# DVE's slot work at the chunk edges of one attention, and the place of POOL's power in another

## What was changed

In the first attention DVE's two lists (`turns`, `waiting`) are no longer emptied at the end of a chunk but carried into the first slot of the next, behind its scan; an entry of `waiting` now carries its chunk. The routing is cut into `routing_scores`, `routing_choice` and `routing_shares`, which for chunks 2 and 3 run in slots (0, 0), (0, 1) and (0, 2); behind the last chunk they run one after the other, and in the mixture's first part (`b == BATCH`) as before. CT moves from slot (0, 3) to (1, 0). In the second attention POOL's `rstd` stands before the normalisation of slot (2, 0) instead of (2, 1).

```diff
-        ... (0, 3): ["CT"] * late,
-        (1, 0): ["P1.0"] if post else ["IM"], ...
+        ... (0, 3): [],
+        (1, 0): ["CT"] * late + ["P1.0"] if post else ["IM"], ...
...
                 elif event == "GTT":
                     dve.wait_ge(done, before[bank] + n)
-                    routing()
+                    if b == BATCH:
+                        routing_scores()
+                        routing_choice()
+                        routing_shares()
...
-            def routing():
+            route_at = [0]
+
+            def routing_scores():
...
                 for t in range(NT):
                     seen = vec.mark(nc.vector.max(top[:, t, :], sel[:, t, :]))
-                hold(dve, vec.sem, seen)
+                route_at[0] = seen
+
+            def routing_choice():
+
+                e, score, sel, rest, w = route
+                hold(dve, vec.sem, route_at[0])
                 for t in range(NT):
                     seen = vec.mark(nc.vector.match_replace(rest[:, t, :], top[:, t, :], sel[:, t, :], -3.0e38))
                 dve.wait_ge(vec.sem, seen)
                 seen = vec.mark(nc.vector.tensor_tensor(w[:], sel[:], rest[:], ALU.not_equal))
                 dve.wait_ge(vec.sem, seen)
-                seen = vec.mark(nc.vector.tensor_tensor(w[:], w[:], score[:], ALU.mult))
-                dve.wait_ge(vec.sem, seen)
+                route_at[0] = vec.mark(nc.vector.tensor_tensor(w[:], w[:], score[:], ALU.mult))
+
+            def routing_shares():
+
+                e, score, sel, rest, w = route
+                dve.wait_ge(vec.sem, route_at[0])
                 seen = vec.mark(nc.vector.tensor_reduce(norm[0][:], w[:], AX.X, ALU.add))
...
-                waiting, turns = [], []
+                waiting, turns = carried
                 for g in range(GROUPS):
                     for i in range(GH):
...
                         for args in turns:
                             turn_out(*args)
-                        for event in waiting:
-                            use(event, b, uses, before)
-                        waiting = slots[g, i]
+                        for args in waiting:
+                            use(*args)
+                        if b > 1 and g == 0:
+                            if i == 0:
+                                routing_scores()
+                            elif i == 1:
+                                routing_choice()
+                            elif i == 2:
+                                routing_shares()
+                        waiting = [(event, b, uses, before) for event in slots[g, i]]
...
-                for args in turns:
-                    turn_out(*args)
-                for event in waiting:
-                    use(event, b, uses, before)
-
+                carried[:] = [waiting, turns]
+
+            carried = [[], []]
             chunks_each(body)
+            waiting, turns = carried
+            for args in turns:
+                turn_out(*args)
+            for args in waiting:
+                use(*args)
+            routing_scores()
+            routing_choice()
+            routing_shares()
             recip(BATCH - 1, GROUPS - 1, 1)
...
-                        if post and (g, i) == (2, 1):
+                        if post and (g, i) == (2, 0):
                             rstd(pool, b + 3 * BATCH, rstd_out)
```

More of the change, by code:

```diff
@@ L103, in layer0_slots @@
     return {
-        (0, 0): ["P0.0"] * post, (0, 1): ["P0.1"] * post + ["K1.0"], (0, 2): ["K1.1"] + ["IM"] * post, (0, 3): ["CT"] * late,
-        (1, 0): ["P1.0"] if post else ["IM"], (1, 1): ["P1.1"] * post + ["K2.0"], (1, 2): ["K2.1", "V0", "V1"],
+        (0, 0): ["P0.0"] * post, (0, 1): ["P0.1"] * post + ["K1.0"], (0, 2): ["K1.1"] + ["IM"] * post, (0, 3): [],
+        (1, 0): ["CT"] * late + ["P1.0"] if post else ["IM"], (1, 1): ["P1.1"] * post + ["K2.0"], (1, 2): ["K2.1", "V0", "V1"],
         (1, 3): ["VR"] + ["W0"] * post,
```

## What the kernel has to compute

```python
x = x + xattn0(layernorm(x), ctx)      # 16 heads of 64, 150 + 4 keys, LoRA on q, k, v, o
x = x + ffn0(layernorm(x), ...)        # 16 experts, 8 chosen, and a shared one
x = x + xattn1(layernorm(x), ctx)      # 16 heads of 8, 154 keys, then a two-layer MLP
x = x + ffn1(layernorm(x), ...)        # 8 experts, threshold gates
# routing of ffn0, for every token
scores = sigmoid(x @ gate_w.T)
sel_scores = scores + expert_bias
inds = top_k(sel_scores, 8)
selected = scores[inds] / scores[inds].sum() * 2.826
# layernorm
(x - mean(x)) / sqrt(var(x) + 1e-5)
```

## The kernel as it stood

| | before |
|---|---|
| time, median of 3 (lowest to highest) | 876.35 us (868.69 to 876.68) |
| profiled execution, time | 870.49 us |
| profiled execution, span | 867.9 us |
| PE busy | 774.7 us (89%) |
| DVE busy | 596.4 us (69%) |
| ACT busy | 536.1 us (62%) |
| POOL busy | 448.7 us (52%) |
| PE share of the chain that ended last | 51% |
| mean granted clock of TensorE | 0.954 |

### Its profile

How to read it: one execution, slowest core, us unless ns; L and a number is a source line. 1 busy time by engine, 2 the same in 40 slices (tenths; PEclk the granted TensorE clock), 3 DMA queues, 4 the chain that set the end, 5 groups by cost and what they waited for, 6 DMA issues and landing times.

```text
span 867.9 us, 14374 instructions
## 1 busy us (share of the span) xinstructions
PE 774.7 (89%) x4169; PEld 576.4 (66%) x4169; DVE 596.4 (69%) x1455; ACT 536.1 (62%) x1653; POOL 448.7 (52%) x553
## 2 busy tenths in 40 slices
PE   9899998998998988999978778878877889999997
PEld 7776675676675766777757555555545566878785
DVE  2566767767574767786856767777747986868785
ACT  1456655645553745555568666757546657878785
POOL 0345443543433955666679575755544434545462
PEclk8889999999999999999987999999899998999999
DMA  9500000200000243333500000000000011222020
GB/s 213 183 1 2 1 1 1 99 1 1 4 1 1 99 131 101 102 119 121 242 2 1 1 2 0 0 1 2 0 1 2 0 51 51 73 68 76 34 66 25
DMA packets 18779, 40.72 MB, mean 47 GB/s; under 512 B 2656, under 2 KB 9056, under 8 KB 18336
## 3 DMA queue, kind: packets, MB, share of 16 engines
q1 hardware_dynamic: 16688, 36.81, 12.9%
q10 hardware_dynamic: 2032, 3.20, 1.5%
HBM read 38.76 MB, written 1.25 MB: 46 GB/s over the span
## 4 chain that ended last, share of the span: by engine, by line
PE 51%; DVE 16%; POOL 13%; issue 11%; ACT 7%; POOLq 1%; DVEq 0%; ACTq 0%
POOL h_lo L1396 6%; PE psum L491 6%; PE psum L493 6%; PE psum L492 6%; PE psum L1031 3%; PE psum L1068 3%; PE psum L2087 3%; POOL probs L1557 3%; PE psum L2088 3%; PE psum L2089 3%; PE psum L1121 2%; PE psum L1047 2%; PE psum L1039 2%; ACT probs L1683 2%; PE psum L922 2%
## 5 line engine op out<-in xcount | busy, mean ns | idle before, releaser
L1683 ACT ACTIVATE probs<-psum,neg_max 128x154 f32<-128x154 f32 x256 | 96.8, 405 | 42.7 <-DVE neg_max L1762 42.6
L1396 POOL TENSOR_TENSOR h_lo<-h,h_hi 128x512 fp32r<-128x512 f32 x68 | 87.8, 1292 | 48.5 <-ACT h_hi L1339 48.3
L668 ACT ACTIVATE probs<-psum,neg_max 128x150 f32<-128x150 f32 x256 | 94.8, 392 | 25.0 <-DVE neg_max L789 25.0
L2225 POOL TENSOR_TENSOR h_lo<-h,h_hi 128x512 fp32r<-128x512 f32 x48 | 63.7, 1327 | 72.1 <-ACT h_hi L2176 72.1
L2318 DVE TENSOR_TENSOR h<-psum,shares 128x512 f32<-128x512 f32 x96 | 65.5, 688 | 28.5 <-ACT psum L2166 27.5
L2166 ACT ACTIVATE psum<-psum,b_cols 128x512 f32<-128x512 f32 x96 | 63.3, 660 | 14.6 <-PE psum L493 12.6
L541 POOL TENSOR_TENSOR rests<-probs,rden 128x88 f32<-128x88 f32 x64 | 21.4, 334 | 98.3 <-DVE rden L817 98.1
L543 POOL TENSOR_TENSOR probs<-probs,rden 128x512 f32<-128x512 f32 x64 | 66.6, 1041 | 0.0
L1557 POOL TENSOR_TENSOR probs<-probs,rden 128x512 f32<-128x512 f32 x64 | 66.6, 1040 | 0.0
L823 DVE COPY probs_t<-psum 128x512 f32<-128x512 f32 x64 | 43.3, 676 | 30.6 <-PE psum L1121 30.6
L2176 ACT ACTIVATE h_hi<-h 128x512 fp32r<-128x512 f32 x96 | 59.8, 624 | 6.8 <-DVE h L2318 6.5
(11 more groups left out here) (259 smaller groups left out, 2284.3 us busy)
## 6 DMA issues: line engine op xcount, KB each, us to landing
shares<-share_dram SPq DMA_DIRECT2D x32, 512.0 KB, 3.6
shares<-share_dram SPq DMA_DIRECT2D x24, 256.0 KB, 3.3
raw<-in_w SPq DMA_DIRECT2D x2, 2048.0 KB, 11.2
raw<-in_w SPq DMA_DIRECT2D x1, 3264.0 KB, 13.4
share_first<-share_dram SPq DMA_DIRECT2D x8, 256.0 KB, 3.2
x_tok<-in_x SPq DMA_DIRECT2D x4, 256.0 KB, 15.3
out<-x_tok SPq DMA_DIRECT2D x4, 256.0 KB, 3.0
wq_t<-in_wq_t ACTq DMA_DIRECT2D x1, 512.0 KB, 4.0
```

The source lines that it names most:

```text
L668: last = nc.scalar.activation(probs[g % 2][:, head, t, :], scores0[t][:, h, :], ACT.Exp, bias=neg_max[g % 2][:, head, t:t + 1], accum_out= ...
L1396: nc.gpsimd.tensor_tensor(h0_lo[e % SPLITS][:], h0[e % 2][:], h0_hi[e % SPLITS][:].bitcast(F32), ALU.subtract)\
L1683: last = nc.scalar.activation(probs1[g % 2][:, i, t, :], scores[i % 2][:, t, 0:CTX], ACT.Exp, bias=neg_max[g % 2][:, i, t:t + 1], accum_ou ...
L2225: engine.tensor_tensor(h1_lo[u % 4][:], src[u % 4][:], h1_hi[u % 4][:].bitcast(F32), ALU.subtract)\
```

## Forecast, written ahead of the run

DVE was taken to hold the whole chain at the first attention's routing edges and to wait for POOL's power in the second; 5 plus 4.5 us, 9.5 us off 876.35 us, gave 867 us, within 859 to 875 us.

## On the chip

Change in run time: -0.73%.

| | before | after |
|---|---|---|
| median of 20 runs (lowest to highest) | 874.73 us (868.69 to 878.1) | 867.41 us (861.82 to 873.04) |
| ratio after to before, 95% interval | | 0.9927 (0.9908 to 0.9946) |
| profiled execution, span | 867.9 us | 867.5 us |

The ratio is taken over all runs and is not the quotient of the two medians, which lie 7.3 us apart; the ratio times 874.73 us is 6.4 us off. The two profiled executions show none of this in their spans. They are one draw each from spreads of 9 and 11 us; the one of before (870.49 us) was among its faster ones, the one of the changed kernel (870.0 us) among its slower ones. So they are read stage by stage here, as distances between the same instructions, and not by their spans.

The account below looks back on a forecast made before the run.

Parts of the forecast that it names:

- 5 us at the edges of the first attention: First attention, two chunk edges with a routing: scanning before the routing was to save 2.5 us each, 5 us together.
- 4.5 us in the second attention: Second attention, three chunks: POOL's power one slot earlier was to save 5.4 us, taken as 4.5 since later waits absorb some.
- 1.8 us per chunk: Second attention: with the power nearly inside POOL's idle time, DVE was to go on about 1.8 us earlier in three chunks.
- PE's idle time and low clock: Per routing edge of the first attention: 1.98 us of PE idle and about 1.7 us of low clock counted as gain.
- the routing stood ahead of the scan: Two first-attention edges: DVE holds the chain 138.64 to 142.07 us before the scan; first exponentials could start some 3 us earlier.
- the second scan would start hardly earlier: First-attention edge: the second scan was to start near 142.5 instead of 142.85 us.
- PE's P product would wait some 1.2 us: First-attention edge: two copies out of PSUM behind the 0.84 us scan make PE's first P product wait about 1.2 us.
- the edge behind the first chunk: First attention, edge behind chunk 0: it has no routing and was to give nothing.

## Review

### Why the prediction was right in its total and where its terms missed

The forecast was 867 us against a measured 867.41 us, from two terms: 5 us at the edges of the first attention, where one chunk of tokens ends and the next begins, and 4.5 us in the second attention. Both were too large. Against the kernel before, the time fell by 6.4 us (ratio 0.9927) and not by 9.5 us. That the total fits so closely is in part luck: the median that it started from, 876.35 us of three runs, was 874.73 us over 20 runs, 1.6 us lower, which made up for most of a gain forecast 2.2 us larger than the 7.3 us between the medians.

**The main cause of the gain is POOL's power in the second attention, computed one slot earlier.** With that line moved alone the kernel took 868.36 us against 873.71 us, ratio 0.9954 (0.9927 to 0.9981), or 4.0 us off; with the first attention's part alone it took 871.78 us, ratio 0.9974 (0.9949 to 1.0), 2.3 us. These two intervals overlap; it is the traces that set the two apart, with 3.6 us against 0.6 us. The mechanism was as forecast: POOL computed the power in idle time (before, it idled 1.28 us ahead of this slot's product; after, 0.32 us, and then computed the power), and DVE's wait of 1.87 us for it disappeared. The forecast took 1.8 us per chunk, 5.4 us for three, and cut that to 4.5 us for waits behind it; the traces show 1.2 us per chunk, 3.6 us. The missing 0.7 us per chunk went in no later wait: DVE's first instruction on the normalised tokens grew from 0.34 to 1.05 us, now that it stands beside POOL's product of 1.04 us and ends 0.08 us behind it. The Trainium skill, "SBUF — State Buffer", section "Who interferes with whom", says that a `tensor_scalar` of DVE in a mode that takes two ports and a POOL instruction exclude each other, and that whichever comes second blocks until the first is through. The trace agrees: POOL 518.93 to 519.97 us, DVE's instruction 519.00 to 520.05 us, its like without POOL 0.34 us. In the other two chunks that instruction took 1.12 and 1.15 us beside POOL's products. Which mode DVE ran in, the trace does not show.

**The term that was mis-sized is the edges, 5 us.** They brought 2.3 us in the runs (0 to 4.5 by the interval) and 0.6 us in the traces. The forecast counted, for each of two edges, PE's idle time and low clock less a new wait of the P product (probabilities times values). Of the steps behind the 5 us:

- That the routing stood ahead of the scan (DVE's maximum of the scores, which the exponentials need) and cost idle time and clock at two edges was right. ACT's idle time fell from 3.98 to 0.70 us and the low clock at those edges is gone; the two edges win 2.1 and 2.0 us in the trace, near the 2.5 us forecast for each.
- That the second scan would start hardly earlier and that PE's P product would wait some 1.2 us was right too: the scan stood at 142.83 us (in the time of before) against 142.85 us, and the wait was 1.00 us.
- That the edge behind the first chunk, which has no routing, gives nothing was wrong. It loses 1.1 us, since the copies carried behind the scan make PE's P product wait 1.00 us there too, with nothing won. PE's wait for the last of these copies grew from 4.2 to 9.1 us in all between 84 and 310 us. With the copies put ahead of the scan again, and only the routing behind it, that edge lost nothing and the kernel took 864.37 us, ratio 0.9893 (0.9853 to 0.9932).
- The move of the transposes of the routing's shares to a slot later was left out of the sum altogether. It costs 2.0 us in chunk 2 and 0.45 us in chunk 3 of the trace: in chunk 2 PE's gap behind the copies grew from 1.09 to 1.93 us, and 0.9 us after it the granted clock fell to 0.51, the 1.2 GHz level, for 3.4 us. With the transposes back in their slot the gap was 1.50 us, the clock stayed full, the loss was gone from the trace, and the kernel took 864.55 us, ratio 0.9907 (0.9873 to 0.9942).

That the carried copies and the moved transposes cost the edges their gain is shown by undoing both: with the routing in pieces behind the scans as the only thing left of the first attention's change, beside the power, the kernel took 860.86 us, ratio 0.9856 (0.9829 to 0.9884). What the change really had to offer in the first attention is 6.4 us of trace, and it kept 0.6 us. Whether the routing had to be cut into three for this, or could stand behind the scan in one piece, was not tested.

What stays open: the edges alone measured 2.3 us in whole runs and 0.6 us in the trace. The steps of the traces fall short in every kernel with the first attention changed, by 1.5 to 2.6 us; for the whole change they add up to 4.2 us, below the interval of 4.7 to 8.0 us. In the mixture between the attentions, which the change hardly touches, the distance to the one trace of before moves by anything from 3.2 us back to 0.9 us ahead, with low clocks at different places, so single traces don't settle this. Nor is it known how much came by the clock: the median granted clock of the runs was 0.948 before, 0.956 with the power alone, 0.950 with the edges alone and 0.956 with the whole change. In the trace of before a low clock follows the late power in each of three chunks (13.6 us in all), with the power moved alone in two (10.2 us).

### What to carry to other kernels

Work that is moved behind the first step of the next stage should be the work that nobody waits for (here the routing), not the copies that another engine's next product needs. A small transposition or copy laid into a slot can be what shortens a gap of the matmul engine; before it is moved, look at which idle time it fills and whether the granted clock holds behind it. When a wait between two engines is taken away, check what the freed instruction now runs beside: here it ran into the other engine's product and gave back 0.7 of 1.87 us.

### What the runs showed of the hardware

- DVE's `tensor_scalar` from SBUF to SBUF (128x128, f32), 0.34 us alone, took 1.05 us beside POOL's `tensor_tensor` of 1.04 us; it ended just behind it. Where no POOL instruction stood beside it, it took at most 0.35 us in all seven traces.
- A DVE `tensor_tensor` of two SBUF inputs, 128x64, took 0.23 us in the routing when POOL stood idle and 0.70 us when it started at 144.46 us inside POOL's product (144.03 to 145.07 us). That is one reason why the routing's first piece took 2.1 us (143.45 to 145.6 us) in its new place. The same section of the Trainium skill's "SBUF — State Buffer" has DVE's second SBUF input contend with a POOL instruction that reads SBUF; the trace agrees.
- In chunk 2, a PE gap of 1.93 us was followed by 3.4 us at half clock in the three kernels that had it (at 158.2, 158.2 and 156.1 us), and gaps of 1.50, 1.12 or 1.09 us at the same place by none in the other four. Gaps of 1.92 to 1.98 us at the two edges, in the kernel before and with the power moved alone, were each followed by 3.4 us at half clock. But a gap's length alone doesn't tell: behind the first attention's last scan PE waits 1.87 to 1.89 us for normalised tokens in all seven traces, and half clock followed in one of them (3.4 us from 285.8 us, with the lists emptied).
